# A four-layer decoder in float32: packed and prefetched weights, a closed-form threshold in one router, and a bf16 spread of the softmax sums

### Which function is being tuned?

```python
# x: 16 x 256 x 128, ctx_1024: 16 x 64 x 128, float32
x = x + L0_attn(layernorm(x)); x = x + L0_xattn(layernorm(x), ctx); x = x + L0_ffn(layernorm(x))
...
x = x + L3_attn(layernorm(x)); x = x + L3_xattn(layernorm(x), ctx); x = x + L3_ffn(layernorm(x))

def L3_ffn(x, Wr, br, W1, b1, W2, b2):          # 8 experts, hidden 512
    def entmax_bisect(X):
        Xs = X * 0.5
        max_val = jnp.max(Xs, axis=-1, keepdims=True)
        tau_lo, tau_hi = max_val - 1.0, max_val - (1.0 / 8) ** 0.5
        f_lo = jnp.sum(jnp.maximum(Xs - tau_lo, 0.0) ** 2, axis=-1, keepdims=True) - 1.0
        def body(i, carry):
            tau_lo, dm, _ = carry
            dm = dm * 0.5
            tau_m = tau_lo + dm
            f_m = jnp.sum(jnp.maximum(Xs - tau_m, 0.0) ** 2, axis=-1, keepdims=True) - 1.0
            return (jnp.where(f_m * f_lo >= 0.0, tau_m, tau_lo), dm, tau_m)
        _, _, tau_m = jax.lax.fori_loop(0, 25, body, (tau_lo, tau_hi - tau_lo, tau_lo))
        p = jnp.maximum(Xs - tau_m, 0.0) ** 2
        return p / jnp.sum(p, axis=-1, keepdims=True)
    gates = entmax_bisect(xt @ Wr + br)
    gates = jnp.where(gates > 1e-9, gates, 0.0)
    h = relu(einsum('td,edf->etf', xt, W1) + b1); y = einsum('etf,efd->etd', h, W2) + b2
    return einsum('etd,te->td', y, gates)

# L2_attn, heads of 64 (L1_xattn likewise, with 64 + 256 keys and no causal mask)
attn = softmax(where(causal_mask, max_neg, einsum('bhid,bjd->bhij', q, k)))
out = einsum('bhij,bjd->bhid', attn, v) ... @ Wout.T
```

### What does the change do?

Four things are changed together. (1) On the host, every block's weights are laid out as one array of 128 rows, already turned, and so is the turned context. One transfer per block brings them; the transfers of the three blocks of a layer are issued at the layer's beginning, each with a semaphore of its own, except `L1_ffn`, whose transfer is issued at its own beginning. `begin` takes the place of `load_and_turn`. (2) The last block's router compares all pairs of the eight logits, works out for every candidate set its size, mean and spread, takes the smallest mean among the sets that fit, and gets the threshold with one inverse root on GpSimd; the 25 steps are gone. (3) For heads of 64 the reciprocal of the sums, present in several copies in the rows, is split into three bf16 parts in three groups of rows by four more VectorE instructions, and each spread matmul is one bf16 matmul instead of a float32 one. (4) The pick matrix for it is filled in three steps.

```diff
+class Held:
+
+
+    def __init__(self, m, ctx, stage):
+        nc = m.nc
+        self.fields, width = FIELDS[stage]
+        self.arrived = m.arrived[stage]
+        self.tile = ctx.enter_context(nc.sbuf_tensor(m.unique(stage + "_weights"), [P, width], F32))
+        self.m, self.stage, self.count = m, stage, 1
+        if stage == "L1_xattn":
+            self.mask = ctx.enter_context(nc.sbuf_tensor(m.unique("masks8"), [P, B * SC + B], U8))
+            self.count = 2
+
+    def fetch(self):
+
+        m, nc, stage = self.m, self.m.nc, self.stage
+        nc.sync.dma_start(self.tile[:, :], m.t[stage + "_weights"]).then_inc(self.arrived, 16)
+        if stage == "L1_xattn":
+            nc.sync.dma_start(self.mask[:, :], m.t["L1_xattn_masks"]).then_inc(self.arrived, 16)
+        return self
...
+    def wait(self, eng):
+        eng.wait_ge(self.arrived, 16 * self.count)
+
+
+def begin(m, held=None, turns=(), extra=None):
 
     nc, sem = m.nc, m.sem
     end_stage(m)
-    with nc.allow_non_contiguous_dma(reason="small biases and gains"), nc.Block() as block:
-        @block.sync
-        def _(sp):
-            for dst, src in loads[0::2]:
-                nc.sync.dma_start(dst, src).then_inc(sem.loaded, 16)
-
+    with nc.Block() as block:
         @block.scalar
         def _(act):
-            for dst, src in loads[1::2]:
-                nc.scalar.dma_start(dst, src).then_inc(sem.loaded, 16)
-            act.wait_ge(sem.loaded, 16 * len(loads))
+            if held:
+                held.wait(act)
 
         @block.tensor
         def _(pe):
-            pe.wait_ge(sem.loaded, 16 * len(loads))
+            if held:
+                held.wait(pe)
             for n, (src, dst) in enumerate(turns):
                 if n >= 2:
                     pe.wait_ge(sem.copied, n - 1)
@@ -165,7 +194,8 @@
         def _(dve):
             for dst, value in m.dve_fills:
                 nc.vector.memset(dst, value)
-            dve.wait_ge(sem.loaded, 16 * len(loads))
+            if held:
+                held.wait(dve)
             for n, (src, dst) in enumerate(turns):
                 a, b = src.shape[0], src.shape[1]
                 dve.wait_ge(sem.turned, n + 1)
...
-        self.pick = sb("pick", [P, PAIRS, P], F32)
+        self.pick = sb("pick", [P, PAIRS, P], BF16)
+        self.pick_rows = sb("pick_rows", [P, 2, PAIRS], F32)
+        self.part = sb("sum_part", [P, 2, S], BF16)
+        self.left = sb("sum_left", [P, S], F32)
+        self.Rp = sb("sum_parts", [P, NB, S], BF16)
...
-    def dve_sums(self, dve, k, bi):
-        m = self.m
+    def dve_sums(self, dve, link, k, bi):
+
+
+        m, nc = self.m, self.m.nc
+        R, left = self.R[:, bi, :], self.left[:, :]
         dve.wait_ge(m.sem.sums_done, (k + 1) * self.PAIRS)
-        m.nc.vector.reciprocal(self.R[:, bi, :], m.s_bank[:, 0:S]).then_inc(m.sem.r_ready, 1)
+        link(nc.vector.reciprocal(R, m.s_bank[:, 0:S]))
+        link(nc.vector.tensor_copy(self.part[:, 0, :], R))
+        link(nc.vector.scalar_tensor_tensor(left, self.part[:, 0, :], m.parts[:, 0:1], R, ALU.mult, ALU.add))
+        link(nc.vector.tensor_copy(self.part[:, 1, :], left))
+        nc.vector.scalar_tensor_tensor(self.Rp[:, bi, :], self.part[:, 1, :], m.parts[:, 1:2], left, ALU.mult, ALU.add
+                                       ).then_inc(m.sem.r_ready, 1)
 
             for i in range(4):
-                last = nc.tensor.matmul(bank[:, i * S:(i + 1) * S], self.pick[:, g * 4 + i, :], self.R[:, bi, :],
+                last = nc.tensor.matmul(bank[:, i * S:(i + 1) * S], self.pick[:, g * 4 + i, :], self.Rp[:, bi, :],
                                         start=True, stop=True)
...
-    def entmax(self, link, logits, w):
...
-        def excess(tau, dst):
-            link(nc.vector.tensor_tensor(t, xs, self.wide(tau), ALU.subtract))
-            link(nc.vector.scalar_tensor_tensor(t, t, 0.0, t, ALU.max, ALU.mult))
-            link(nc.vector.tensor_reduce(dst[:, :], t, AX.X, ALU.add))
-            link(nc.vector.tensor_scalar(dst[:, :], dst[:, :], -1.0, None, ALU.add))
-
-        link(nc.vector.tensor_scalar(xs, logits[:, :, :], 0.5, None, ALU.mult))
-        link(nc.vector.tensor_reduce(mid[:, :], xs, AX.X, ALU.max))
-        link(nc.vector.tensor_scalar(lo[:, :], mid[:, :], -1.0, None, ALU.add))
-        link(nc.vector.tensor_scalar(dm[:, :], mid[:, :], -float(np.float32(0.125 ** 0.5)), None, ALU.add))
-        link(nc.vector.tensor_tensor(dm[:, :], dm[:, :], lo[:, :], ALU.subtract))
-        excess(lo, f_lo)
+    def entmax(self, dve, link, s, logits, w):
+        nc, sem = self.m.nc, self.m.sem
+        shape = [P, self.T, 8, 8]
+        xs, t, pairs, least = self.a[:, :, :], self.b[:, :, :], self.big[:, :, :, :], self.eq[:, :, :, :]
+        inv, mean, rest, fits = (x[:, :, :] for x in (self.inv, self.mean, self.rest, self.fits))
+        low, root, one = self.low, self.root, self.one
+        other, mine = xs.unsqueeze(2).broadcast_to(shape), xs.unsqueeze(3).broadcast_to(shape)
+        link(nc.vector.tensor_reduce(one[:, :], logits[:, :, :], AX.X, ALU.max))
+        link(nc.vector.tensor_tensor(xs, logits[:, :, :], self.wide(one), ALU.subtract))
+        link(nc.vector.tensor_scalar(xs, xs, 0.5, -2.0, ALU.mult, ALU.max))
         yield
-        for _ in range(25):
-            link(nc.vector.tensor_scalar(dm[:, :], dm[:, :], 0.5, None, ALU.mult))
-            link(nc.vector.tensor_tensor(mid[:, :], lo[:, :], dm[:, :], ALU.add))
-            excess(mid, f)
-            link(nc.vector.tensor_tensor(f[:, :], f[:, :], f_lo[:, :], ALU.mult))
-            link(nc.vector.scalar_tensor_tensor(f[:, :], f[:, :], 0.0, dm[:, :], ALU.is_ge, ALU.mult))
-            link(nc.vector.tensor_tensor(lo[:, :], lo[:, :], f[:, :], ALU.add))
-            yield
-        link(nc.vector.tensor_tensor(t, xs, self.wide(mid), ALU.subtract))
+        link(nc.vector.tensor_tensor(pairs, other, mine, ALU.is_ge))
+        yield
+        nc.vector.tensor_reduce(inv, pairs, AX.X, ALU.add)
+        link(nc.vector.tensor_tensor(least, pairs, other, ALU.mult))
+        link(nc.vector.reciprocal(inv, inv))
+        yield
+        nc.vector.tensor_tensor(pairs, least, other, ALU.mult)
+        link(nc.vector.tensor_reduce(mean, least, AX.X, ALU.add))
+        link(nc.vector.tensor_tensor(mean, mean, inv, ALU.mult))
+        yield
+        link(nc.vector.tensor_reduce(rest, pairs, AX.X, ALU.add))
+        link(nc.vector.tensor_scalar(rest, rest, -1.0, 1.0, ALU.mult, ALU.add))
+        nc.vector.tensor_tensor(t, mean, mean, ALU.mult)
+        link(nc.vector.tensor_tensor(rest, rest, inv, ALU.mult))
+        link(nc.vector.tensor_tensor(rest, rest, t, ALU.add))
+        yield
+        link(nc.vector.tensor_tensor(t, mean, xs, ALU.subtract))
+        link(nc.vector.tensor_tensor(t, t, t, ALU.mult))
+        link(nc.vector.tensor_tensor(fits, t, rest, ALU.is_le))
+        link(nc.vector.tensor_tensor(t, fits, mean, ALU.mult))
+        link(nc.vector.tensor_reduce(low[:, :], t, AX.X, ALU.min))
+        yield
+        link(nc.vector.tensor_tensor(t, t, self.wide(low), ALU.is_equal))
+        link(nc.vector.tensor_tensor(t, t, fits, ALU.mult))
+        link(nc.vector.tensor_tensor(t, t, rest, ALU.mult))
+        nc.vector.tensor_reduce(one[:, :], t, AX.X, ALU.max).then_inc(sem.ms_ready, 1)
+        yield
+        yield
+        dve.wait_ge(sem.rms_ready, s + 1)
+        link(nc.vector.tensor_tensor(one[:, :], one[:, :], root[:, :], ALU.mult))
+        link(nc.vector.tensor_tensor(low[:, :], low[:, :], one[:, :], ALU.subtract))
+        link(nc.vector.tensor_tensor(t, xs, self.wide(low), ALU.subtract))
         link(nc.vector.scalar_tensor_tensor(t, t, 0.0, t, ALU.max, ALU.mult))
-        link(nc.vector.tensor_reduce(f[:, :], t, AX.X, ALU.add))
-        link(nc.vector.reciprocal(f[:, :], f[:, :]))
-        link(nc.vector.tensor_tensor(t, t, self.wide(f), ALU.mult))
+        link(nc.vector.tensor_reduce(one[:, :], t, AX.X, ALU.add))
+        yield
+        link(nc.vector.reciprocal(one[:, :], one[:, :]))
+        link(nc.vector.tensor_tensor(t, t, self.wide(one), ALU.mult))
         link(nc.vector.scalar_tensor_tensor(w, t, 1e-9, t, ALU.is_gt, ALU.mult))
 
...
+    def pool(self, pool, s):
+
+        if self.kind != "entmax":
+            return
+        pool.wait_ge(self.m.sem.ms_ready, s + 1)
+        self.m.nc.gpsimd.tensor_tensor(self.root[:, :], self.one[:, :], self.m.minus_half[:, 0:self.T], ALU.pow
+                                       ).then_inc(self.m.sem.rms_ready, 1)
...
+def L3_ffn(m, held):
+    E, C = 8, 4
     with ExitStack() as ctx:
...
-        W1 = sb("w1", [P, E, F], F32)
-        W2 = sb("w2", [P, E, C, D], F32)
-        b1 = sb("b1", [P, E, C], F32)
-        b1raw = sb("b1_raw", [E * C, P], F32)
-        b2 = sb("b2", [E, D], F32)
-        rW, rb = sb("router_w", [P, E], F32), sb("router_b", [1, E], F32)
```

(163 more changed lines are left out.)

258 lines of the change are left out of this document (110 added, 148 removed).

### Where does the old version spend its time?

How to read it: one execution, slowest core, us unless ns; L and a number is a source line. 1 busy time by engine, 2 the same in 40 slices (tenths; PEclk the granted TensorE clock), 3 DMA queues, 4 the chain that set the end, 5 groups by cost and what they waited for, 6 DMA issues and landing times. The chain is left out here.

```text
span 6603.9 us, 76642 instructions
## 1 busy us (share of the span) xinstructions
PE 5732.4 (87%) x28507; PEld 3187.2 (48%) x28507; DVE 3112.6 (47%) x7189; ACT 2231.4 (34%) x3992; POOL 1100.8 (17%) x1534
## 2 busy tenths in 40 slices
PE   6998979997998899999979888877789769975999
PEld 3445644443454455555543355555534347762333
DVE  4663433333664544454435444446555433337653
ACT  2331124442332444444414344431133213322334
POOL 1220000001543233333310033330000000000000
PEclk8997879997998999999989899998889869997999
DMA  0000010000000000000000000000000000000000
GB/s 27 1 0 3 0 33 0 0 0 1 1 0 13 1 1 1 1 1 1 1 14 0 8 1 1 1 5 0 16 4 1 2 13 1 0 26 0 0 1 13
DMA packets 35536, 32.40 MB, mean 5 GB/s; under 512 B 9898, under 2 KB 28291, under 8 KB 34972
## 3 DMA queue, kind: packets, MB, share of 16 engines
q1 hardware_dynamic: 20346, 18.79, 1.0%
q10 hardware_dynamic: 14882, 9.48, 0.5%
HBM read 26.16 MB, written 2.10 MB: 4 GB/s over the span
## 5 line engine op out<-in xcount | busy, mean ns | idle before, releaser
L2469 PE MATMUL expert_sum<-hidden,w 128*128 128x512 f32 x1536 | 827.5, 622 | 32.2 <-DVE hidden L2623 31.8
L2623 DVE TENSOR_TENSOR hidden<-hidden,weight_wide 128x512 f32<-128x512 f32 (+1 forms) x736 | 508.0, 692 | 644.1 <-ACT hidden L2548 633.6
L2548 ACT ACTIVATE hidden<-hidden_up,b 128x512 f32<-128x512 f32 x576 | 395.9, 687 | 683.6 <-PE hidden_up L2450 683.5
L2450 PE MATMUL hidden_up<-tokens_T,w 128*128 128x512 f32 x1152 | 602.1, 605 | 0.0
L2469 PEld LDWEIGHTS expert_sum<-hidden,w 128*128 128x128 f32 x1536 | 269.5, 192 | 352.4 <-issue 247.6
L1648 ACT ACTIVATE probs_T<-scores_T 128x1024 f32<-128x1024 f32 (+1 forms) x256 | 236.0, 922 | 353.2 <-PE scores_T L1636 352.3
L2450 PEld LDWEIGHTS hidden_up<-tokens_T,w 128*128 128x128 f32 x1152 | 222.4, 195 | 275.1 <-issue 250.4
L794 ACT ACTIVATE probs_T<-scores_T 128x1536 f32<-128x1536 f32 x128 | 185.8, 1451 | 409.4 <-PE scores_T L776 409.4
L726 DVE TENSOR_REDUCE negmax<-work 128x4 f32<-128x1024 f32 (+1 forms) x192 | 233.2, 1219 | 155.0 <-PE work L717 154.8
L2615 DVE TENSOR_TENSOR hidden<-hidden_up,gate 128x512 f32<-128x512 f32 (+1 forms) x224 | 154.7, 690 | 307.8 <-ACT gate L2543 307.4
L1688 PE MATMUL values<-probs_T,V 128*64 128x256 f32 (+1 forms) x2048 | 251.7, 366 | 50.4 <-ACT attn_out_T L1717 48.6
(11 more groups left out here) (434 smaller groups left out, 10756.5 us busy)
## 6 DMA issues: line engine op xcount, KB each, us to landing
w<-L_ffn_W_dram SPq DMA_DIRECT2D x2, 2048.0 KB
out_dram<-X SPq DMA_DIRECT2D x1, 2048.0 KB, 8.7
sel_f<-c_sel_dram SPq DMA_DIRECT2D x1, 1024.0 KB
w<-L_ffn_sW_dram ACTq DMA_DIRECT2D x2, 512.0 KB
wq<-L_xattn_Wq_dram SPq DMA_DIRECT2D x2, 512.0 KB
wkv<-L_xattn_Wkv_dram ACTq DMA_DIRECT2D x1, 1024.0 KB
w_raw<-L_ffn_gate_up_proj_dram ACTq DMA_DIRECT2D x2, 512.0 KB
w_gate<-n_kernel_gating_EDF_dram SPq DMA_DIRECT2D x1, 1024.0 KB
```

The lines of the kernel that those rows point to most:

```text
L2450: nc.tensor.matmul(m.up_banks[j % 4][0:x.rows, :], x.up, mine, start=True, stop=True).then_inc(sem.hidden_full, 1)
L2469: nc.tensor.matmul(m.y_banks[g % 2][:, :], x.down, hidden[0:x.rows, j % RING, :], start=c == 0 and down_bias is None, stop=c == N - 1).the ...
L2548: nc.scalar.activation(hidden[0:x.rows, j % RING, :], m.up_banks[j % 4][0:x.rows, :], x.act, bias=0.0 if x.bias is None else x.bias).then_ ...
L2623: nc.vector.tensor_tensor(own, own, wide[0:x.rows, n % 3, :], ALU.mult).then_inc(sem.scaled, 1)
```

### How long did it take before?

| | before |
|---|---|
| median of 3 runs | 6606.08 us (6604.91 to 6615.39) |
| profiled execution | 6605.78 us, span 6603.9 us |
| mean granted TensorE clock | 0.919 of full speed |
| PE busy | 5732.4 us (87%) |
| PEld busy | 3187.2 us (48%) |
| DVE busy | 3112.6 us (47%) |
| ACT busy | 2231.4 us (34%) |
| POOL busy | 1100.8 us (17%) |

### Faster or slower?

Change in run time: -3.9%.

The changed kernel takes 6347.93 us (median of 4 runs, 6342.51 to 6358.07), beside 6605.49 us for the kernel before on the same chip (median of 4): a ratio of 0.9609, 95% interval 0.9593 to 0.9626. That is 258 us less; 282 us were forecast. The profiled execution's span went from 6603.9 to 6340.8 us, 263.1 us less.

The account below looks back on a forecast made before the run. The prediction held that all three changed places lie on the path that sets the end: beginnings 165 us, spread 75 and last router 42, together 282 us less, giving 6325 us, range 6280 to 6390.

Parts of the forecast that it names:

- the beginnings of the blocks: Block starts, where all engines stand while weights land: 165 us less, from load waits, turns and two blocks without turns.
- the last router: Last block's router: closed form of about 13 us replaces the bisection whose first use holds TensorE 54.7 us; 42 us less.
- the spread of the softmax sums: Blocks with heads of 64: 256 float32 matmuls of 128.4 us become bf16 ones of 35 us; 75 us of 93 counted.
- the turns of weights on TensorE: Block beginnings: 87 turns at 0.43 us each go, about 37 us.
- a guess of 25 us: Beginnings of the two blocks without turns: another 25 us saved, an estimate.
- 30 us for loads that stay: Beginnings: the load of each layer's first block and of the one block fetching for itself remain, about 30 us.
- The first use: Last router's first use: holds TensorE for 54.7 us; the new form takes about 13 us, so 42 us less.
- the three later uses: Last router's later uses: they lie behind expert matmuls, so no saving was counted for them.
- the way to a slower time: Longer chain before the spread stalls TensorE in 32 sequences at about 10 us and packed loads come late: about 6640 us; 0.02 for slower.

### Why was the prediction right, and where its terms were off?

The main cause of the 258 us is three separate savings on the path that sets the end, as forecast: the beginnings of the blocks (115.8 us by the timelines), the last router (with the bisection put back alone the last block took 90.7 us longer) and the spread of the softmax sums (with the float32 spread put back alone its two blocks took 64.5 us longer). That the total came so near is in part luck: the beginnings gave 49 us and the spread 10.5 us less than forecast, the last router 49 us more, and these errors cancel.

**The beginnings: forecast 165 us, measured 115.8.** The beginning of a block is the time from the last write of the residual to its first statistics. The forecast summed the waits of TensorE and VectorE that the list of waits put down to a transfer (132 us), added the turns of weights on TensorE (37 us) and a guess of 25 us, and took off 30 us for loads that stay. The turns were priced about right: in `L1_ffn` 37 of them took 15.5 us, 0.42 us each. What was mis-sized is the reading of the list. The largest case is `L1_attn`: the list had 20.0 us of TensorE waiting for the transfer of the gains, but that block's beginning did not shrink at all (24.6 to 25.9 us). The timeline of the kernel before shows why; VectorE had the data after 5.49 us and then worked on the weights themselves, and TensorE's wait, which starts at the barrier, merely carries the name of the transfer:

```profile
1583.50 0.76 DVE L1201 CAST wb<-wqkv_raw 128x128 bf16<-128x128 f32 x1 [5.49 <-DMA gain<-L_attn_q_gain_dram]
...
1595.07 0.23 DVE L1218 CAST wout_raw<-wq 128x128 f32<-128x128 bf16 x1
1597.04 0.18 PEld L155 LDWEIGHTS work<-ident,wqkv_raw 128*128 128x128 f32 x1 [19.99 <-DMA gain<-L_attn_q_gain_dram]
```

The rounding of the weights is still there, and VectorE still waits 3.63 us for the load, the first of its layer. The 1.9 us that the load got shorter were lost again, since the first conversion behind it took 4.04 us instead of 0.76 (the last section shows it). Elsewhere the waits also hold barriers and fills that stay: the blocks whose weights now come ahead still begin with 3.4 to 9.4 us between the last write of the residual and their first statistics. Where nothing of that kind hid behind the label, the row was a good measure: `L0_ffn` waited 21.8 us for its last load, and its beginning shrank by 20.2 us. The two blocks without turns, guessed at 25 us, gave 18.4 (12.4 and 6.0).

**The spread: forecast 75 us, measured 64.5.** TensorE's time for the spread fell by 88.2 us (128.4 to 40.2), 2.76 us for each of 32 sequences. In `L2_attn` the steady distance between sequences fell from 37.6 to 34.8 us, so all of it was on the path there. Two reciprocals that follow each other, in the kernel before and in the changed one:

```profile
3871.49 1.76 DVE L1722 RECIPROCAL one_over_sum<-sums 128x256 f32<-128x256 f32 x1 [1.19 <-PE sums L1707]
3909.05 1.76 DVE L1722 RECIPROCAL one_over_sum<-sums 128x256 f32<-128x256 f32 x1 [1.18 <-PE sums L1707]
...
3776.20 1.76 DVE L1702 RECIPROCAL one_over_sum<-sums 128x256 f32<-128x256 f32 x1 [1.19 <-PE sums L1684]
3810.97 1.76 DVE L1702 RECIPROCAL one_over_sum<-sums 128x256 f32<-128x256 f32 x1 [1.19 <-PE sums L1684]
```

In `L1_xattn` it fell from 73.9 to 71.6 us, 2.3 us. Where the pipeline drains, less is won. In `L2_attn` it drains at every fourth sequence, and the 1.6 us or so that the four splitting instructions take stand in the open there. In `L1_xattn` they do so only at its end, where TensorE waited 1.7 us longer and then ran at a granted clock of 0.54 instead of 0.70. With the reciprocal spread in one part, without these instructions, the two blocks were 11.1 us shorter together. What takes the other 0.4 us per sequence in `L1_xattn` was not found. The Trainium skill ("FP8 and Floating Point Precision", TensorE Precision Notes) gives four passes for true float32. In busy time the ratio here is 128.4 to 40.2, or 3.2, so less than four.

**The last router: forecast 42 us, measured 90.7.** The router is used four times, once for each 1,024 tokens. The first use did what was forecast: TensorE's wait for it fell from 54.7 to 13.9 us, 40.8 us less. The step that failed is that the three later uses would cost nothing, hidden behind expert matmuls. They ran beside these matmuls and slowed them down. Here is the kernel before while its second use of the bisection runs: a window of 58 us with the bisection and one of 48 us right after it (us, then busy us and instructions of PE, PEld, DVE, ACT and POOL, then the granted clock, the DMA share and GB/s):

```profile
6054.00:6112.00 58.00, 47.25 (x102) 16.30 (x101) 51.48 (x218) 17.97 (x28) 0.00 (x0) 1.00 0.00 1
6112.00:6160.00 48.00, 47.42 (x123) 19.75 (x121) 17.24 (x26) 21.98 (x34) 0.00 (x0) 1.00 0.00 1
```

With the bisection VectorE is the full engine (51.48 of 58 us) and TensorE idles 10.75 us; without it TensorE is busy for 47.42 of 48. The timeline of the kernel before shows one chunk of it (a chunk is 128 hidden units of one expert; TensorE makes them, VectorE scales them by the router's weights, and TensorE projects them down):

```profile
6062.07 0.69 DVE L2623 TENSOR_TENSOR hidden<-hidden,weight_wide 128x512 f32<-128x512 f32 x1
...
6062.68 0.16 DVE L2754 TENSOR_SCALAR width<-width 128x8 f32<-128x8 f32 x1
...
6062.82 1.12 PE L2469 MATMUL expert_sum<-hidden,w 128*128 128x512 f32 x2 [0.29 <-DVE hidden L2623]
...
6064.66 0.69 DVE L2623 TENSOR_TENSOR hidden<-hidden,weight_wide 128x512 f32<-128x512 f32 x1
...
6065.41 1.12 PE L2469 MATMUL expert_sum<-hidden,w 128*128 128x512 f32 x2 [0.61 <-DVE hidden L2623]
```

One step of about 2 us and one scaling of 0.69 us make 2.59 us on VectorE for each chunk, and TensorE, which waits for every scaling, goes at that pace: from 6040 to 6109 us 26 scalings follow each other, each 2.59 us after the one before. Right behind the bisection the scalings follow each other after 1.72 us three times and 2.23 us once, 1.85 us on average:

```profile
6120.37 0.69 DVE L2623 TENSOR_TENSOR hidden<-hidden,weight_wide 128x512 f32<-128x512 f32 x1 [1.02 <-ACT hidden L2548]
6122.09 0.69 DVE L2623 TENSOR_TENSOR hidden<-hidden,weight_wide 128x512 f32<-128x512 f32 x1 [1.02 <-ACT hidden L2548]
6124.32 0.69 DVE L2623 TENSOR_TENSOR hidden<-hidden,weight_wide 128x512 f32<-128x512 f32 x1 [1.54 <-ACT hidden L2548]
```

So a use of the bisection held the chunks up by about 26 times 0.74 us, 19 us (an estimate from these distances). The changed kernel has no such stretch. Its closed form ran from 5827 to 5846 us in the second use, and in the window over it TensorE is never idle:

```profile
5830.00:5888.00 58.00, 58.00 (x137) 23.74 (x136) 30.49 (x64) 25.11 (x40) 2.02 (x1) 1.00 0.00 1
```

The three stretches with the later uses shrank by 16.7, 15.3 and 20.1 us: from the statistics of the second 1,024 tokens to those of the third (155.4 to 138.7 us), from there to those of the fourth (154.2 to 138.9), and from there to the end of the run (287.8 to 267.7). The stretch before them, which holds the first use, shrank by 40.6 us (79.4 to 38.8). Together that is the 92.7 us by which the last block got shorter. That VectorE as a whole was 47% busy hid this: it was 89% busy where it mattered.

**What the forecast named as the way to a slower time** was a stall of TensorE in every sequence behind the longer VectorE chain. The steady distances between sequences (34.8 and 71.6 us) show that there is none: they are the same with the four instructions and without them.

### What carries over to other kernels?

Before a wait is booked as the price of a load, look in the timeline at what the other engines do in it: the label names only the last event that the profile could tie to it, and work that stays may hide there. "It runs beside the matmuls" is shown only when, chunk by chunk, the side work and the engine's own share of the chunk together fit within the time of that chunk's matmuls; compare the two per chunk (here 2.59 us against 1.85), not over the run. Packing and turning weights on the host and fetching them ahead are two savings, worth 68.5 and 47.3 us here (with the packed weights loaded at each block's own beginning, 47.3 us came back), and can be tried one by one.

### What did the hardware show beside?

The same code at the start of the run took 476.5 to 498.2 us in the six profiles (`L0_attn`). TensorE's granted clock differed in its first stretch. Here is the window of 64 to 124 us of the changed kernel:

```profile
64.00:124.00 60.00, 53.69 (x285) 23.85 (x284) 32.39 (x51) 16.65 (x30) 10.74 (x16) 0.83 0.00 1
```

And the same window with the float32 spread put back, which changes nothing here:

```profile
64.00:124.00 60.00, 53.72 (x194) 22.54 (x194) 24.79 (x43) 10.16 (x17) 6.97 (x12) 0.57 0.00 1
```

The engine was busy for the same 53.7 us in both, but at 0.57 it was mostly at the lower level (1.2 GHz) and got through fewer instructions; the body was 16.9 us longer (498.2 against 481.3). With the bisection put back the body was as long (498.0), though the row for the window gives a granted clock of 1.00:

```profile
64.00:124.00 60.00, 56.05 (x173) 21.37 (x174) 24.71 (x39) 10.08 (x17) 6.95 (x12) 1.00 0.00 1
```

Its matmuls do not bear that figure out: those of 32x512 take 1.06 us each (the median) up to 127 us, as in the run at 0.57, and 0.59 us behind, and the trace has no clock record before 127 us. The Trainium skill ("TensorE: Matmul & The Clock Gate", Part 1) says that the start at the low clock varies from run to run and is under 1% of a typical span. 16.9 of 6425.6 us agrees with that, and it is still a quarter of what the spread's change gave.

In the beginning of `L1_attn` after the change one conversion took 4.04 us that took 0.76 us before, while GpSimd was filling a large tile:

```profile
1555.54 6.03 POOL L191 MEMSET V<- 128x5120 f32 x9 [314.08 <-POOLq L128]
1555.94 4.04 DVE L1212 CAST wb<-L_attn_weights 128x128 bf16<-128x128 f32 x1 [3.63 <-DMA L_attn_weights<-L_attn_weights_dram]
```

In the kernel before the conversion also fell into such a fill, but began 3.7 us into it instead of 0.4. The transfers of the next blocks' weights, which run here after the change, are not needed for it. With every block's weights loaded at its own beginning none was under way (the DMA share from 1565.0 to 1568.2 us was 0.00), and the conversion still took 3.07 us:

```profile
1563.68 4.37 POOL L191 MEMSET V<- 128x5120 f32 x1 [310.10 <-POOLq L128]
1565.05 3.07 DVE L1212 CAST wb<-L_attn_weights 128x128 bf16<-128x128 f32 x1 [3.61 <-DMA L_attn_weights<-L_attn_weights_dram]
```

The first instruction of the fill takes 4.37 us, and in all six profiles the conversion ends 0.08 us after it, wherever in the fill it began (0.4 to 3.7 us into it). So the fill held it up, as far as the traces show; no run moves the fill away.
